# Softmax exponentials over pairs of score chunks in an 8-core attention and gated-FFN block

## The chip, the cores and the metric

The kernel runs on all eight cores of one Trainium2 chip. Each core computes one of eight batch elements, with the same program and the same weights, and no data passes between cores. The metric is the device time of the slowest core, in microseconds (us). An engine is TensorE (PE), VectorE (DVE), ScalarE (ACT), GpSimd (POOL) or SyncE (SP).

## What is computed

```python
# S = E = 2048; 16 heads of 128; 4 key/value heads; INTER = 5632; 8 batch elements
xn = layernorm(x)
q, k, v = xn @ Wq.T, xn @ Wk.T, xn @ Wv.T         # per head; rms-norm and rotary on q, k
Rq, Rk = xn @ Wrq.T, xn @ Wrk.T                   # 12 heads of rank 32
bias = einsum('bhsr,bhtr->bhst', Rq, Rk)
sym = bias[:, :4]; sym = (sym + sym.transpose(0, 1, 3, 2)) * 0.5
bias = concat([sym, bias[:, 4:]]) * graph_scale   # heads 12 to 15: zero
scores = q @ k.T / sqrt(128) + bias               # causal mask
attn = softmax(scores); s = (attn @ v) @ Wo.T
g = silu(down(silu(gate(xn) * gate_s) * (up(xn) * up_s)) * down_s)
y = x + s * g
```

## The kernel before

The kernel is a row of blocks: layer norm and transposes, the projections, the gated FFN (the longest part), attention, the output projection, and the final product. Within a block each engine has its own instruction list in program order, and they meet at semaphores only.

The change lies in attention, the blocks `p4g0` to `p4g3`. Query rows are cut into four groups g of 512. For each g, all 16 heads h are done one after the other. A head has nch = 4g + 4 chunks j of 128 key rows, with keys on the partitions: a chunk's scores are a 128x512 f32 tile that fills one PSUM bank. `sc_ps` has four such banks, used round and round (`ich` counts chunks over all heads of a group).

PE (lines 1053 to 1139). For chunk j it issues the score matmul (L1069), for h < 12 a bias matmul of 32 rows (L1076) and for h < 4 a second one (L1085). Then for j >= 3 it issues the output matmul of chunk j-3 (L1108: values times exponentials, accumulated in `o_ps`) and its sum matmul (L1113: a column of ones times the exponentials, in `sm_ps`). After the last chunk the remaining three chunks follow with no scores between (L1121, L1126). At j = 2 of the next head it broadcasts the reciprocal sums of the head before over the partitions (L1096). Before a chunk's scores it waits until the bank is free (`eEx` at least ich - 3), before an output matmul until that chunk's exponentials are there (`eEx`).

DVE. The last four chunks of each head (j >= 4g; all of them in group 0) get a causal mask added in PSUM (L1150), which raises `eMk`. After each head DVE multiplies the output with the broadcast reciprocal (L1157), and stands there until ACT has copied it; only then it takes the next head's masks.

ACT. One exponential for each chunk (L1177, from `sc_ps` to `ptb` in SBUF, raising `eEx`), after `eMk` for a masked chunk and `eC` for another. After the head's last output matmul it copies the sums (L1185), takes ln (L1187) and exp of minus that (L1190), waits for the broadcast and copies it to SBUF (L1195). The next head's exponentials stand behind all of this.

SP stores each head's output and loads the queries of a group at its start.

Of the kernel before, what the change touches and what calls it, by code (L numbers as in the profile page):

```python
# [11 lines left out]
AF = mybir.ActivationFunctionType  # L12
# [35 lines left out]
def build_program(taps=(), stop_after=None):  # L48
# [53 lines left out]
    with ExitStack() as L0:  # L102
# [792 lines left out]
        if go("p4"):  # L895
            with ExitStack() as SP:
# [9 lines left out]
                ptb = sb("p4_ptb", [128, 16 * 512], BF16)  # L906
# [8 lines left out]
                sc_ps = SP.enter_context(nc.psum_tensor("p4_sc", [128, 4 * 512], F32))  # L915
# [107 lines left out]
                eC = sem("eC"); eMk = sem("eMk"); eEx = sem("eEx"); eAV = sem("eAV")  # L1023
                eSm = sem("eSm"); eB2 = sem("eB2"); eBE = sem("eBE"); eNo = sem("eNo")
                eQl = sem("eQl"); eSp = sem("eSp")
                for g in range(NG):
                    nch = 4 * g + 4
                    with nc.Block(f"p4g{g}") as block:
                        base_eC = eC.v
                        base_eMk = eMk.v  # L1030
                        base_eEx = eEx.v
# [25 lines left out]
                        def _(tensor):  # L1057
                            tensor.wait_ge(eQl.h, eQl.v)
                            ich = 0
                            for h in range(NH):  # L1060
                                kv = h // 4
                                if h >= 2:
                                    tensor.wait_ge(eNo.h, base_eNo + h - 1)
                                hbase = ich
                                for j in range(nch):
                                    if ich >= 4:
                                        tensor.wait_ge(eEx.h, base_eEx + ich - 3)
                                    po = (ich % 4) * 512
                                    last = tensor.matmul(  # L1069
                                        sc_ps[:, po:po + 512],  # L1070
                                        kfm[:, kv * S + j * 128: kv * S + (j + 1) * 128],
# [30 lines left out]
                                        eB2.inc()  # L1102
                                    if j >= 3:
                                        jj = j - 3
                                        tensor.wait_ge(eEx.h, base_eEx + hbase + jj + 1)
                                        if jj == 0 and h >= 1:
                                            tensor.wait_ge(eSm.h, base_eSm + h)
                                        tensor.matmul(  # L1108
                                            o_ps[:, (h % 2) * 512:(h % 2) * 512 + 512],
                                            vsb[:, jj * 512 + kv * 128: jj * 512 + (kv + 1) * 128],  # L1110
                                            ptb[:, jj * 512:(jj + 1) * 512],
                                            start=(jj == 0), stop=False)
                                        tensor.matmul(  # L1113
                                            sm_ps[0:1, 0:512],
                                            onesc[:, :], ptb[:, jj * 512:(jj + 1) * 512],
                                            start=(jj == 0), stop=False)
                                for jj in range(max(0, nch - 3), nch):
                                    tensor.wait_ge(eEx.h, base_eEx + hbase + jj + 1)
                                    if jj == 0 and h >= 1:
                                        tensor.wait_ge(eSm.h, base_eSm + h)  # L1120
                                    mm = tensor.matmul(  # L1121
                                        o_ps[:, (h % 2) * 512:(h % 2) * 512 + 512],
                                        vsb[:, jj * 512 + kv * 128: jj * 512 + (kv + 1) * 128],
                                        ptb[:, jj * 512:(jj + 1) * 512],
                                        start=(jj == 0), stop=(jj == nch - 1))
                                    mm2 = tensor.matmul(  # L1126
                                        sm_ps[0:1, 0:512],
                                        onesc[:, :], ptb[:, jj * 512:(jj + 1) * 512],
                                        start=(jj == 0), stop=(jj == nch - 1))
                                if True:  # L1130
                                    mm2.then_inc(eAV.h, 1)
                                    eAV.inc()
                            tensor.wait_ge(eSm.h, base_eSm + NH)
                            mm = tensor.matmul(
                                rb_ps[:, 0:512], onesr[:, :],
# [5 lines left out]
                        @block.vector  # L1141
                        def _(vector):
                            ich = 0
                            for h in range(NH):
                                for j in range(nch):
                                    if j >= 4 * g:
                                        vector.wait_ge(eC.h, base_eC + ich + 1)
                                        po = (ich % 4) * 512
                                        k = j - 4 * g
                                        vector.tensor_tensor(  # L1150
                                            sc_ps[:, po:po + 512], sc_ps[:, po:po + 512],
                                            masks[:, k * 512:(k + 1) * 512], ALU.add
                                        ).then_inc(eMk.h, 1)
                                        eMk.inc()
                                    ich += 1
                                vector.wait_ge(eBE.h, base_eBE + h + 1)
                                vector.tensor_tensor(  # L1157
                                    ogs[:, h * 512:(h + 1) * 512],
                                    o_ps[:, (h % 2) * 512:(h % 2) * 512 + 512],
                                    rb_sb[:, (h % 2) * 512:(h % 2) * 512 + 512],  # L1160
                                    ALU.mult).then_inc(eNo.h, 1)
                                eNo.inc()

                        @block.scalar
                        def _(scalar):
                            ich = 0
                            nmk = 0
                            for h in range(NH):
                                for j in range(nch):
                                    po = (ich % 4) * 512  # L1170
                                    if j >= 4 * g:
                                        nmk += 1
                                        scalar.wait_ge(eMk.h, base_eMk + nmk)
                                    else:
                                        scalar.wait_ge(eC.h, base_eC + ich + 1)
                                    col = 4 * h + g
                                    scalar.activation(  # L1177
                                        ptb[:, j * 512:(j + 1) * 512],
                                        sc_ps[:, po:po + 512], AF.Exp,
                                        bias=bneg_b[:, col:col + 1]).then_inc(eEx.h, 1)  # L1180
                                    eEx.inc()
                                    ich += 1
                                scalar.wait_ge(eAV.h, base_eAV + h + 1)
                                so = (h % 2) * 512
                                scalar.copy(sums_sb[0:1, so:so + 512], sm_ps[0:1, 0:512])  # L1185
# [254 lines left out]
```

## Time and profile before

| | us |
|---|---|
| median of 2 runs | 5041.47 (5031.93 to 5051.0) |
| profiled execution | 5088.04 |
| its span, slowest core (core 4) | 5086.5 |
| spans of cores 0 to 3 | 4997.1 to 5021.4 |
| spans of cores 4 to 7 | 5049.4 to 5086.5 |
| attention on core 4, first score matmul to last broadcast | about 3250 to 4680 |

The page gives for each engine its busy time and its share of the span, and for each group of instructions (line, engine, operation, tiles) the count, the busy time, the mean duration and the idle time of the engine just before. The chain of work that ended last, on the page, follows only some 4% of the span here and doesn't reach attention, so the reading goes by groups, waits, windows and the order of instructions in single heads. PE's durations in a row overlap (a matmul's row is longer than the distance to the next), so its pace is read from starts. "PEclk" is the clock granted to TensorE as a share of 2.4 GHz, averaged over the window; 0.50 is 1.2 GHz throughout.

### The profile page before, as it was taken

How to read it: one execution, taken by the hardware profiler on the slowest of the kernel's cores; microseconds unless marked ns; L12 is line 12 of the kernel's file. 1: busy time of each engine (PE TensorE's matmuls, PEld its weight loads, DVE VectorE, ACT ScalarE, POOL GpSimd, SP SyncE). 2: the span in 40 equal slices, each digit the busy share in tenths (PEclk: the TensorE clock that was granted, in tenths of full speed). 3: DMA queues.
4: the chain of work that ended last, by engine and by line, in shares of the span. 5: the costliest groups of instructions: out<-in, count | busy, mean ns of one | idle time of the engine just before them, and what ended most of it. 6: DMA issues, size and time to landing. Idle time of an engine off the chain costs nothing. (4 is left out here: it accounts for less than half of the span.)

```text
span 5086.5 us, 38770 instructions; the slowest of 8 cores (4997.1 to 5086.5 us)
## 1 busy us (share of the span) xinstructions
PE 4204.5 (83%) x15274; PEld 1504.6 (30%) x15274; DVE 809.7 (16%) x888; ACT 1006.8 (20%) x1310; POOL 316.0 (6%) x311
## 2 busy tenths in 40 slices
PE   2666577778999999889999989579989989997983
PEld 1222122223444444334444434111111111111433
DVE  7032233331000000001000000121211110011005
ACT  2120122220000000000000000243433343334112
POOL 0000000001111110011111100000000000000000
PEclk9978777778988899999999999655565565557996
DMA  3202412116766654467787444300000000001448
GB/s 133 46 5 25 103 27 31 27 23 71 75 67 62 63 61 77 79 75 75 78 79 76 62 79 75 111 13 22 9 22 5 5 22 3 5 4 51 59 70 290
DMA packets 546947, 287.86 MB, mean 57 GB/s; under 512 B 456787, under 2 KB 528468, under 8 KB 539732
## 3 DMA queue, kind: packets, MB, share of 16 engines
q0 software_dynamic: 498480, 162.55, 29.4%
q1 hardware_dynamic: 48292, 122.82, 7.0%
q8 instruction: 129, 2.11, 0.2%
q14 instruction: 46, 0.38, 0.0%
HBM read 397.53 MB, written 50.33 MB: 88 GB/s over the span
## 5 line engine op out<-in xcount | busy, mean ns | idle before, releaser
L856 PE MATMUL p_dps<-p_hfm,p_dwb 128*128 128x512 bf16 x2816 | 629.3, 387 | 79.7 <-ACT p_gout L874 59.5
L784 PE MATMUL p_gps<-xn_fm,p_gwb 128*128 128x512 bf16 x2816 | 661.7, 396 | 37.2 <-DMA p_uwb<-wu 37.2
L791 PE MATMUL p_ups<-xn_fm,p_uwb 128*128 128x512 bf16 x2816 | 658.3, 395 | 0.0
L1177 ACT ACTIVATE p_ptb<-p_sc,st_bnegb 128x512 bf16<-128x512 f32 x640 | 421.0, 690 | 532.8 <-DVE p_sc L1150 296.3
L856 PEld LDWEIGHTS p_dps<-p_hfm,p_dwb 128*128 128x128 bf16 x2816 | 279.2, 99 | 429.9 <-issue 113.4
L784 PEld LDWEIGHTS p_gps<-xn_fm,p_gwb 128*128 128x128 bf16 x2816 | 284.7, 101 | 400.3 <-issue 159.9
L791 PEld LDWEIGHTS p_ups<-xn_fm,p_uwb 128*128 128x128 bf16 x2816 | 283.8, 101 | 359.9 <-issue 118.1
L1069 PE MATMUL p_sc<-p_qg,p_kfm 128*128 128x512 bf16 x640 | 340.2, 540 | 46.4 <-DMA p_qg<-sp_q 46.4
L817 DVE SCALAR_TENSOR_TENSOR p_hfm<-p_ups,c_ups,p_sg 128x1024 bf16<-128x1024 f32 x88 | 113.0, 1284 | 1567.7 <-ACT p_sg L806 1567.7
L806 ACT ACTIVATE p_sg<-p_gps,c_gates 128x1024 f32<-128x1024 f32 x88 | 98.0, 1114 | 1160.8 <-PE p_ups L791 1160.8
L1108 PE MATMUL p_o<-p_ptb,p_vsb 128*128 128x512 bf16 x448 | 255.7, 571 | 62.6 <-ACT p_ptb L1177 62.4
L670 PE MATMUL p_qps<-xn_fm,p_wbuf 128*128 128x512 bf16 x1024 | 262.8, 422 | 39.1 <-DMA p_wbuf<-wq 39.1
L1150 DVE TENSOR_TENSOR p_sc<-p_sc,p_masks 128x512 f32<-128x512 f32 x256 | 174.4, 698 | 733.5 <-PE p_sc L1076 363.0
L1076 PE MATMUL p_sc<-p_rqs,p_rku 32*128 32x512 bf16 x480 | 269.8, 562 | 0.0
L1240 PE MATMUL p_sps<-p_osb,p_wob 128*128 128x512 bf16 x1024 | 223.2, 381 | 35.7 <-DMA p_wob<-wo 35.7
L1113 PE MATMUL p_sm<-p_ptb,c_onesc 128*1 128x512 bf16 x448 | 247.0, 551 | 0.0
L766 POOL DMA_DIRECT2D p_gwb<-wg x88 | 100.8, 1145 | 1187.4 <-PE p_ups L791 1060.6
L670 PEld LDWEIGHTS p_qps<-xn_fm,p_wbuf 128*128 128x128 bf16 x1024 | 106.7, 107 | 206.2 <-issue 113.6
L1069 PEld LDWEIGHTS p_sc<-p_qg,p_kfm 128*128 128x128 bf16 x640 | 63.3, 101 | 336.4 <-issue 334.8
L1240 PEld LDWEIGHTS p_sps<-p_osb,p_wob 128*128 128x128 bf16 x1024 | 100.6, 98 | 159.1 <-issue 39.7
L637 PE MATMUL p_rot<-p_rsrow,c_onesr 1*128 1x512 f32 x128 | 79.4, 748 | 79.8 <-ACT p_rsrow L730 79.8
L874 ACT ACTIVATE p_gout<-p_dps,c_downs 128x1024 bf16<-128x1024 f32 x32 | 34.1, 1111 | 509.5 <-PE p_dps L856 475.7
(135 smaller groups left out, 2453.2 us busy)
## 6 DMA issues: line engine op xcount, KB each, us to landing
p_gwb<-wg POOLq DMA_DIRECT2D x88, 512.0 KB, 6.3
p_uwb<-wu POOLq DMA_DIRECT2D x88, 512.0 KB, 8.1
p_dwb<-wd POOLq DMA_DIRECT2D x88, 512.0 KB, 5.9
p_xt<-x SPq DMA_DIRECT2D x32, 1024.0 KB, 7.1
y<-p_outb SPq DMA_DIRECT2D x16, 1024.0 KB, 10.7
p_wbuf<-wq POOLq DMA_DIRECT2D x16, 512.0 KB, 6.2
sp_q<-p_qout SPq DMA_DIRECT2D x64, 128.0 KB, 1.8
sp_g<-p_gout SPq DMA_DIRECT2D x32, 256.0 KB, 2.8
```

Source lines behind the costliest of these rows:

```text
L670: mm = tensor.matmul(qps[:, po + q4 * 512:po + (q4 + 1) * 512], wv_[:, ec * 128:(ec + 1) * 128], xn_cols(ec, hh * 1024 + q4 * 512, 512), s ...
L784: tensor.matmul(gps[:, po + q4 * 512:po + (q4 + 1) * 512], gw_[:, ec * 128:(ec + 1) * 128], xn_cols(ec, hh * 1024 + q4 * 512, 512), start= ...
L791: mm = tensor.matmul(ups[:, po + q4 * 512:po + (q4 + 1) * 512], uw_[:, ec * 128:(ec + 1) * 128], xn_cols(ec, hh * 1024 + q4 * 512, 512), s ...
L817: vector.scalar_tensor_tensor(hfm[:, ic * 1024:(ic + 1) * 1024], ups[:, po:po + 1024], ups_c[:, ic:ic + 1], sg[:, po:po + 1024], ALU.mult, ...
L856: mm = tensor.matmul(dps[:, oc4 * 1024 + q4 * 512: oc4 * 1024 + (q4 + 1) * 512], wv_[:, oc4 * 128:(oc4 + 1) * 128], hfm[:, ic * 1024 + q4 ...
L1069: last = tensor.matmul(sc_ps[:, po:po + 512], kfm[:, kv * S + j * 128: kv * S + (j + 1) * 128], qg[:, h * 512:(h + 1) * 512], start=True, ...
L1076: last = tensor.matmul(sc_ps[:, po:po + 512], rku[l * 32:(l + 1) * 32, oc * S + j * 128: oc * S + (j + 1) * 128], rqs[l * 32:(l + 1) * 32, ...
L1108: tensor.matmul(o_ps[:, (h % 2) * 512:(h % 2) * 512 + 512], vsb[:, jj * 512 + kv * 128: jj * 512 + (kv + 1) * 128], ptb[:, jj * 512:(jj + ...
L1113: tensor.matmul(sm_ps[0:1, 0:512], onesc[:, :], ptb[:, jj * 512:(jj + 1) * 512], start=(jj == 0), stop=False)
L1150: vector.tensor_tensor(sc_ps[:, po:po + 512], sc_ps[:, po:po + 512], masks[:, k * 512:(k + 1) * 512], ALU.add).then_inc(eMk.h, 1)
L1177: scalar.activation(ptb[:, j * 512:(j + 1) * 512], sc_ps[:, po:po + 512], AF.Exp, bias=bneg_b[:, col:col + 1]).then_inc(eEx.h, 1)
L1240: mm = tensor.matmul(sps[:, po + q4 * 512:po + (q4 + 1) * 512], wv_[:, ec * 128:(ec + 1) * 128], osb[:, ec * S + q4 * 512: ec * S + (q4 + ...
```

## The change

Chunks 2p and 2p + 1 of a head form a pair, in two neighbouring banks of `sc_ps`. ACT takes one exponential over both banks (1024 columns) and raises `eEx` once a pair. For a pair with masked chunks it waits for both masks, and in all cases for the scores of both chunks. PE waits for a free pair of banks at even chunks only, and before an output matmul it waits for the pair that the chunk is in. The masks' addresses follow. nch and 4g are even, so that a pair is either all masked or not at all. The chunks of scores, the masks, the output and sum matmuls and their order stay as they are.

```diff
@@ -1062,10 +1062,12 @@
                                 hbase = ich
+                                pbase = ich // 2
                                 for j in range(nch):
-                                    if ich >= 4:
-                                        tensor.wait_ge(eEx.h, base_eEx + ich - 3)
-                                    po = (ich % 4) * 512
+                                    pr = ich // 2
+                                    if pr >= 2 and ich % 2 == 0:
+                                        tensor.wait_ge(eEx.h, base_eEx + pr - 1)
+                                    po = (pr % 2) * 1024 + (ich % 2) * 512
                                     last = tensor.matmul(
@@ -1102,7 +1104,7 @@
                                     if j >= 3:
                                         jj = j - 3
-                                        tensor.wait_ge(eEx.h, base_eEx + hbase + jj + 1)
+                                        tensor.wait_ge(eEx.h, base_eEx + pbase + jj // 2 + 1)
@@ -1115,7 +1117,7 @@
                                 for jj in range(max(0, nch - 3), nch):
-                                    tensor.wait_ge(eEx.h, base_eEx + hbase + jj + 1)
+                                    tensor.wait_ge(eEx.h, base_eEx + pbase + jj // 2 + 1)
@@ -1145,7 +1146,7 @@
-                                        po = (ich % 4) * 512
+                                        po = ((ich // 2) % 2) * 1024 + (ich % 2) * 512
@@ -1166,20 +1167,21 @@
                             for h in range(NH):
-                                for j in range(nch):
-                                    po = (ich % 4) * 512
-                                    if j >= 4 * g:
-                                        nmk += 1
+                                for p in range(nch // 2):
+                                    j0, j1 = 2 * p, 2 * p + 1
+                                    nb = sum(1 for j_ in (j0, j1) if j_ >= 4 * g)
+                                    nmk += nb
+                                    if nb:
                                         scalar.wait_ge(eMk.h, base_eMk + nmk)
-                                    else:
-                                        scalar.wait_ge(eC.h, base_eC + ich + 1)
+                                    scalar.wait_ge(eC.h, base_eC + ich + 2)
+                                    po = ((ich // 2) % 2) * 1024
                                     col = 4 * h + g
                                     scalar.activation(
-                                        ptb[:, j * 512:(j + 1) * 512],
-                                        sc_ps[:, po:po + 512], AF.Exp,
+                                        ptb[:, j0 * 512:(j0 + 2) * 512],
+                                        sc_ps[:, po:po + 1024], AF.Exp,
                                         bias=bneg_b[:, col:col + 1]).then_inc(eEx.h, 1)
                                     eEx.inc()
-                                    ich += 1
+                                    ich += 2
```

## Rows read from the trace of the kernel before

**Rows 1.** The page: busy time and share of the span by engine.

```profile
span 5086.5 us, 38770 instructions; the slowest of 8 cores (4997.1 to 5086.5 us)
PE 4204.5 (83%) x15274; PEld 1504.6 (30%) x15274; DVE 809.7 (16%) x888; ACT 1006.8 (20%) x1310; POOL 316.0 (6%) x311
```

**Rows 2.** The page, groups: exps and masks; count, busy, mean ns, idle before.

```profile
L1177 ACT ACTIVATE p_ptb<-p_sc,st_bnegb 128x512 bf16<-128x512 f32 x640 | 421.0, 690 | 532.8 <-DVE p_sc L1150 296.3
...
L1150 DVE TENSOR_TENSOR p_sc<-p_sc,p_masks 128x512 f32<-128x512 f32 x256 | 174.4, 698 | 733.5 <-PE p_sc L1076 363.0
```

**Rows 3.** The page, groups: a ScalarE activation of 1024 columns in the FFN.

```profile
L806 ACT ACTIVATE p_sg<-p_gps,c_gates 128x1024 f32<-128x1024 f32 x88 | 98.0, 1114 | 1160.8 <-PE p_ups L791 1160.8
```

**Rows 4.** Waits, 3150 to 4700 us: us in total, times, longest.

```profile
PE p_o L1108 <- ACT p_ptb L1177: 62.4, 55, 2.7
```

**Rows 5.** Instructions in time, group 0 head 1: start, us, engine, line.

```profile
3264.82 2.48 DVE L1150 TENSOR_TENSOR p_sc<-p_sc,p_masks 128x512 f32<-128x512 f32 x4
...
3265.60 2.48 ACT L1177 ACTIVATE p_ptb<-p_sc,st_bnegb 128x512 bf16<-128x512 f32 x4 [1.50 <-DVE p_sc L1150]
...
3266.55 0.59 PE L1108 MATMUL p_o<-p_ptb,p_vsb 128*128 128x512 bf16 x1 [2.26 <-ACT p_ptb L1177]
```

**Rows 6.** Instructions in time, the end of a slow head (group 3, head 9).

```profile
4526.15 0.69 ACT L1177 ACTIVATE p_ptb<-p_sc,st_bnegb 128x512 bf16<-128x512 f32 x1 [1.44 <-DVE p_sc L1150]
...
4526.23 0.61 PE L1121 MATMUL p_o<-p_ptb,p_vsb 128*128 128x512 bf16 x1
...
4527.28 0.61 PE L1121 MATMUL p_o<-p_ptb,p_vsb 128*128 128x512 bf16 x1
...
4529.39 0.39 PE L1069 MATMUL p_sc<-p_qg,p_kfm 128*128 128x512 bf16 x1
```

**Rows 7.** Instructions in time, the end of a fast head (group 3, head 13).

```profile
4634.62 0.69 ACT L1177 ACTIVATE p_ptb<-p_sc,st_bnegb 128x512 bf16<-128x512 f32 x1 [0.16 <-DVE p_sc L1150]
...
4636.31 0.69 ACT L1177 ACTIVATE p_ptb<-p_sc,st_bnegb 128x512 bf16<-128x512 f32 x1 [0.16 <-DVE p_sc L1150]
...
4635.25 0.38 PE L1108 MATMUL p_o<-p_ptb,p_vsb 128*128 128x512 bf16 x1
...
4636.49 0.39 PE L1121 MATMUL p_o<-p_ptb,p_vsb 128*128 128x512 bf16 x1
```

**Rows 8.** Windows (single heads; heads 1 to 11): us, busy by engine, PEclk, DMA.

```profile
3462.62:3484.16 21.54, 21.52 (x44) 3.66 (x43) 3.49 (x5) 7.49 (x12) 0.00 (x0) 0.50 0.02 7
3595.24:3614.49 19.25, 18.77 (x35) 3.60 (x35) 3.49 (x5) 7.49 (x12) 0.00 (x0) 0.50 0.02 7
3794.14:3825.89 31.75, 31.73 (x63) 5.29 (x63) 3.49 (x5) 10.24 (x16) 0.00 (x0) 0.50 0.02 5
4046.93:4074.41 27.48, 27.04 (x51) 4.98 (x51) 3.49 (x5) 10.25 (x16) 0.00 (x0) 0.50 0.01 5
4278.21:4320.34 42.13, 41.94 (x83) 6.92 (x83) 3.49 (x5) 12.99 (x20) 0.00 (x0) 0.50 0.01 4
4493.24:4529.39 36.15, 35.53 (x68) 6.51 (x67) 3.49 (x5) 12.99 (x20) 0.00 (x0) 0.50 0.01 4
3462.62:3667.10 204.48, 197.86 (x399) 37.44 (x398) 38.41 (x55) 82.42 (x132) 0.00 (x0) 0.57 0.02 7
3765.20:4074.41 309.21, 304.17 (x587) 55.47 (x587) 38.40 (x55) 112.66 (x176) 0.00 (x0) 0.52 0.02 5
4196.40:4598.12 401.72, 394.82 (x775) 71.54 (x774) 38.40 (x55) 142.90 (x220) 0.00 (x0) 0.53 0.01 4
4529.39:4563.77 34.38, 33.64 (x68) 6.35 (x67) 3.49 (x5) 13.00 (x20) 0.00 (x0) 0.55 0.01 5
4617.91:4637.76 19.85, 17.20 (x52) 3.67 (x51) 3.49 (x5) 12.99 (x20) 0.00 (x0) 0.83 0.02 7
3370.36:3382.41 12.05, 10.01 (x19) 1.93 (x19) 3.09 (x5) 4.90 (x8) 0.00 (x0) 0.50 0.03 11
3338.17:3348.62 10.45, 8.13 (x19) 1.77 (x19) 3.09 (x5) 4.90 (x8) 0.00 (x0) 0.67 0.04 14
```

More of the change, by code:

```diff
@@ L1129, in _ @@
                                         start=(jj == 0), stop=(jj == nch - 1))
-                                if True:
-                                    mm2.then_inc(eAV.h, 1)
-                                    eAV.inc()
+                                mm2.then_inc(eAV.h, 1)
+                                eAV.inc()
                             tensor.wait_ge(eSm.h, base_eSm + NH)
```

## The prediction

> **What bounds the kernel now.** I began with the page's busy times: TensorE (PE) is busy 83% of the 5086.5 us span and ScalarE (ACT) 20% [rows 1]. The edit touches only the attention stage, so the question is who waits for whom in there. The groups of instructions give 640 exponentials (exps) of 690 ns, with ACT idle 532.8 us just before them, and 256 mask additions on VectorE (DVE) of 698 ns, with DVE idle 733.5 us before them [rows 2]: both are fed by PE and have room. PE in turn waits for exps 62.4 us in 55 places, about one for each of the 64 (group g, head h) rounds, always at the round's first output matmul, L1108 [rows 4]. There ACT has just done the chain between heads (sums, ln, exp, copy of the broadcast), and the exps of the new head stand behind it. So PE sets the length of attention, with a short ACT or DVE chain exposed at each head's start. PE's own pace has two levels. In the windows of single heads the granted clock is 0.50 in some, the lower level (1.2 GHz), and in others more [rows 8]: in a slow head an output and a sum matmul take 1.05 us together (4526.23 to 4527.28) [rows 6], in a fast one 0.62 (half of 4635.25 to 4636.49) [rows 7].
>
> **Part 1: fewer exp instructions.** 640 of 690 ns become 320 of twice the width. The trace has no exp of 1024 elements, but another function of that width, also out of PSUM and with a per-partition operand, takes 1114 ns [rows 3]. An exp of 512 costs 690, so the doubling costs about 0.43 us, and I take 1.12 us for a pair; the bounds are 1.11 (that row) and 1.38 (two exps, no gain), and I stay at the row's end, as it differs in the function alone. At 1.38 each of the 109 places of parts 2 and 3 would cost 0.26 us more, 28 us. ACT saves 320 x (1.38 - 1.12) = 83 us of work. I cost that at nothing: ACT is idle 532.8 us before exps, and where PE waits, it waits for the first exp, not for a queue of them. If ACT were the bound, these 83 us would come off the time (a rival, below).
>
> **Part 2: the head's first output matmul waits for a pair.** L1108 for chunk 0 now needs the exp over chunks 0 and 1. Chunk 1's scores are long there, since PE has issued chunks 2 and 3 before it; in groups 1 to 3 the loss is the longer exp alone, 0.427 us, in heads 1 to 15: 45 x 0.43 = 19.4 us. (The few heads that show no wait now I take to be at its edge; were they 0.4 us away from it, 2 us would be saved.) Heads 0 have nothing of a head before them on ACT and keep slack. In group 0 every chunk is masked: four masks go in 2.48 us, 0.62 each, from 3264.82, the first exp starts at 3265.60 and PE goes on at 3266.55 [rows 5]. The pair must wait for the second mask, 0.62 us more, and then runs 0.43 longer: 1.05 us in 15 heads, 15.8 us. The second pair could start at 3267.46 and be there at 3268.84, when PE comes to chunk 2 at the earliest at 3267.60 + 1.24 (two chunks at 0.62): no more is lost.
>
> **Part 3: the head's last chunks.** The last four chunks are masked in all groups, and chunk nch-2 now waits for the mask of chunk nch-1 and a 1.12 us exp. *Slow heads:* the last exp starts at 4526.15 [rows 6]. The pair would end at 4527.27, and release takes 0.26 us (exp start 3265.60 + 0.69 to 3266.55 at PE [rows 5]): 4527.53, when PE comes to chunk nch-2 at 4527.28. A hole of 0.25 us in 36 heads (h < 12, groups 1 to 3) and in head 0 of group 0, which has the same order: 9.2 us. *Fast heads* (h >= 12, no bias matmuls): the exps of 4634.62 and 4636.31 become pair starts. Pair A arrives at 4634.62 + 1.12 + 0.26 = 4636.00 against 4635.25, pair B at 4637.69 against 4636.49 [rows 7]: holes of 0.75 and then 0.45, together 1.20 us, in 12 heads: 14.4 us. Nothing behind covers it: the sums copy, ln, exp, broadcast and the next head's wait all start from the last of these matmuls. In the unmasked middle of such a head a pair is there sooner than pair A by the mask (698 ns and its release, some 0.8 us) [rows 2]: against the 0.75 us late of A it just fits. A further wait on ACT (eMk and then eC) I cost at nothing; at 0.05 us a masked pair on the path it is 3 us.
>
> Parts 2 and 3 are 19.4 + 15.8 + 9.2 + 14.4 = 58.8 us. What is freed: PE needs a bank pair free only at even chunks, and it had already waited for that pair at an output matmul, so nothing is lost or won there. DVE, SP and the DMAs keep their order.
>
> **Part 4: the clock.** Slow heads of groups 1 to 3 differ: a head whose granted clock stays at 0.50 takes 36.15 us in group 3, one with 0.55 takes 34.38 [rows 8]. The extra comes from short fast stretches, and those of h < 12 begin just after the head's closing run: the output and sum matmuls of the last four chunks with no scores between and no hole (4526.23 to 4529.39 [rows 6], the last of them and the next head's first score matmul being the border: 0.39 us instead of 0.61). Part 3 puts its 0.25 us hole in the middle of that run. At stake, as all-slow heads less what the stretches took: group 1: 3 x 21.54 + 8 x 19.25 - 204.48 = 14.1; group 2: 3 x 31.75 + 8 x 27.48 - 309.21 = 5.9; group 3: 3 x 42.13 + 8 x 36.15 - 401.72 = 13.9 us [rows 8]; 33.9 together. That the run is sensitive is seen in group 2, where the stretch of heads 1 to 11 has 0.52 [rows 8], most of its heads 0.50, though they have the same run without a hole: it only just suffices. I take nine tenths as lost, 30.5 us; bounds 0 and 33.9. In group 0 the run stays whole, but heads grow by 1.05 us and the rises fall where they may; a slow head there is 12.05, a risen one 10.45 [rows 8]; three heads lost, 3 x 1.6 = 4.8, bounds -5 and 16.
>
> PE is busy 35.53 us of the 36.15 us head and its clock is still 0.50 [rows 8]. The Trainium skill, "TensorE: Matmul & The Clock Gate", section "Why this matters for your kernels", says that steady activity brings the full clock and only long idle gaps take it away; by that the small holes would cost no clock and the sum would stop at 58.8 us (rival A). The row speaks against it, since a head with next to no idle time is not at the full clock.
>
> **Sum.** 58.8 + 30.5 + 4.8 = 94.1 us. The profiled execution took 5088.04 around a span of 5086.5, and would take 5182; it stands 0.9% over the median of 5041.47 of two runs, whose time the same sum is put on: 5135.6, say 5136 us, 1.9% slower.
>
> **Rivals.**
> A: *the clock is not touched.* Only the waits of parts 2 and 3 count: 5041 + 59 = 5100, with bounds of the exp's length 5090 to 5112. For it: the hole is 0.25 us in a run of over 4 us. Against: most heads of group 2 fail to rise even without one.
> B: *slower by over 2%: the fast heads lose their clock too.* Heads h >= 12 run at 0.83 [rows 8] and have most to lose: a chunk of three matmuls takes 0.845 us (half of the 1.69 between the exps of 4634.62 and 4636.31 [rows 7]), and at the slow pace of 1.05 / 2 per matmul [rows 6] 1.58. For 16, 12 and 8 chunks, of which about three quarters, two thirds and half are fast, that is 9, 6 and 3 us a head, 72 us over 12 heads. The tail holes of 1.20 us come shortly before the idle time at the head's border (PE is busy 17.20 of 19.85 us [rows 8]). If they hold the clock low for a third of the fast part longer, 24 us are added: 5160. It decides from 7 us on, since 2% lies at 5142. Against: the clock already falls at these heads' borders, so it can mostly fall earlier, while PE waits anyway.
> C: *faster: ACT's 83 us are on the path*, 4958 us. By the Trainium skill, "ScalarE: Activation LUTs", section "Rules for kernel authors", each activation has a fixed part besides its length, which pairing halves. Against: ACT is idle before 640 exps for longer than it works on them [rows 2].
> D: *nothing*: PE comes later to all waits than I read and the slack takes the longer exps; 5041 within 15. Against: the 55 waits are there now.
>
> **Chances.** Forecast (5120 to 5155) 0.57; A 0.22; B 0.13; C 0.03; D 0.05. The range 5095 to 5165 leaves out C, D, a little of A, and the upper part of B, under 2 in 10. Two per cent, about what a measurement of this kernel can tell from no change, is 101 us, close above my sum: slower by over 2% takes B and four tenths of the forecast's case, 0.36; faster 0.03; within 2% 0.61.
>
> **What would show it.** In the profile after: 320 exps of about 1120 ns; PE's wait for exps at L1108 up from 62 to about 100 us; a new wait of L1121 for exps of 0.25 us in slow heads and 1.2 us (some of it still at L1108, where chunk nch-4 lies) in fast ones, 24 us in total; in groups 1 to 3 most heads below 12 at a granted clock of 0.50, at 36.8 us in group 3. If those heads still show 0.55, rival A is right. If heads h >= 12 fall well below 0.83, it is B. If L1121 has no wait at all, my release times are wrong and with them parts 3 and 4.

## The result, and the profile after

The kernel with pairs is slower by 1.1%: the ratio of its times to those of the kernel before is 1.0109, 95% interval [1.0074, 1.0143]. On the median of 5041.47 us shown at first that is 5096 us, with the interval 5079 to 5114; the medians of all executions, those of the first median included, are 5123.16 us (27 runs) against 5078.76 us (26 runs). The forecast was 5136 us, within 2%, in a range of 5095 to 5165. The measured value lies about 1 us inside the lower edge of the range, beside rival A (5100) and not beside the forecast. The ratio leaves executions out in which one die ran at a lower clock, and for the same reason the rows of after are those of core 4 (span 5077.3 us) and not of its slowest core. Only the page's two groups just below are of the slowest core.

The page's groups of after, the exps and the first output matmuls (count, busy us, mean ns, idle before, releaser):

```profile
L1179 ACT ACTIVATE p_ptb<-p_sc,st_bnegb 128x1024 bf16<-128x1024 f32 x320 | 352.0, 1115 | 643.8 <-DVE p_sc L1151 338.4
...
L1110 PE MATMUL p_o<-p_ptb,p_vsb 128*128 128x512 bf16 x448 | 255.1, 569 | 101.5 <-ACT p_ptb L1179 101.5
```

An exp of a pair takes 1115 ns, the predicted 1.12 us [rows 3], and ACT's work on exps falls from 421.0 [rows 2] to 352.0 us. PE's idle time before L1110 (the L1108 of before) is 101.5 us. The waits of core 4 (us in total, times, longest):

```profile
PE p_o L1110 <- ACT p_ptb L1179: 103.2, 73, 3.9
...
PE p_rb L1098 <- ACT p_recip L1192: 24.8, 30, 1.7
```

The wait at L1110 was 62.4 in 55 places [rows 4]; "about 100" was forecast. The wait at the broadcast (L1098) was 26.4 in 33 places before. The new wait at the head's end is there too, on core 4:

```profile
L1123 PE MATMUL p_o<-p_ptb,p_vsb 128*128 128x512 bf16 x192 | 106.7, 556 | 9.2 <-ACT p_ptb L1179 5.3
```

The four groups of attention on core 4, from the first score matmul of one group to that of the next (the last ends where ScalarE starts to copy the last broadcast), first before, then after. The columns are those of rows 8: length, then PE busy, PE's weight loads, DVE, ACT and POOL busy, granted clock, DMA.

```profile
3250.20:3442.20 192.00, 137.38 (x288) 27.96 (x289) 49.87 (x80) 79.83 (x129) 0.00 (x0) 0.62 0.07 22
3442.20:3734.90 292.70, 262.43 (x545) 49.81 (x545) 55.86 (x80) 121.47 (x193) 0.00 (x0) 0.59 0.05 15
3734.90:4155.60 420.70, 391.12 (x801) 72.35 (x801) 55.86 (x80) 165.46 (x257) 0.00 (x0) 0.57 0.03 10
4155.60:4680.70 525.10, 505.50 (x1056) 92.97 (x1056) 55.17 (x79) 208.86 (x320) 0.00 (x0) 0.58 0.01 4
```

```profile
3182.40:3397.70 215.30, 146.54 (x288) 28.77 (x289) 49.87 (x80) 75.56 (x97) 0.00 (x0) 0.56 0.06 20
3397.70:3702.10 304.40, 263.24 (x544) 50.29 (x544) 55.85 (x80) 108.11 (x129) 0.00 (x0) 0.60 0.04 14
3702.10:4131.40 429.30, 386.25 (x801) 72.00 (x801) 55.86 (x80) 143.85 (x161) 0.00 (x0) 0.59 0.03 10
4131.40:4669.20 537.80, 508.63 (x1056) 93.97 (x1056) 55.16 (x79) 178.83 (x193) 0.00 (x0) 0.58 0.01 4
```

Group 0 grows by 23 us and its granted clock falls from 0.62 to 0.56; the others grow by 12, 9 and 13 us at a clock that hardly moves (0.59, 0.57, 0.58 to 0.60, 0.59, 0.58). Attention as a whole grows by 56 us, about the whole difference (1.1% of 5041.47 is 55 us).

These rows also split the 56 us. PE's idle time is a row's length less its PE busy time: it grows by 14.1, 10.9, 13.5 and 9.6 us, 48 us in all. PE's busy time, for the same matmuls, grows by 8 us: 9.2 in group 0, and next to nothing net (0.8, -4.9 and 3.1) in the other three.

The attention stage can be cut out of each profile in this way, on all eight cores. It is steadier than the kernel's time: before, its length is 1428 to 1435 us over the cores (1430.5 on core 4), after 1484 to 1495. The experiments are read by it first. Each row below is one profiled execution, the mean over its eight cores, in us, with the granted clock of groups 0 to 3. How well a row repeats is seen in groups that an edit leaves alone: group 0 takes 191.8 to 193.1 us in the five kernels e1, e2, e4, e5 and e9 that do not touch it. For the reordered kernels, from e7 on, it is worse; e11 and e12 are the same program.

| kernel | group 0 | 1 | 2 | 3 | attention | clock, groups 0 to 3 |
|---|---|---|---|---|---|---|
| before | 193.1 | 292.4 | 421.3 | 525.1 | 1432.0 | 0.605 0.596 0.567 0.580 |
| after | 214.6 | 307.5 | 429.1 | 537.5 | 1488.7 | 0.569 0.590 0.588 0.581 |
| e1 tail pairs | 193.1 | 298.1 | 424.9 | 531.3 | 1447.4 | 0.604 0.600 0.574 0.580 |
| e2 start pairs | 192.4 | 302.1 | 423.8 | 531.2 | 1449.4 | 0.603 0.584 0.580 0.577 |
| e3 group 0 pairs | 215.1 | 293.5 | 421.3 | 524.2 | 1454.1 | 0.560 0.595 0.567 0.581 |
| e4 inner pairs | 192.6 | 292.4 | 420.2 | 525.5 | 1430.7 | 0.606 0.596 0.569 0.578 |
| e5 wide hole | 191.8 | 318.5 | 439.8 | 550.4 | 1500.6 | 0.609 0.556 0.560 0.559 |
| e6 delay, no pairs | 213.0 | 294.2 | 421.1 | 524.7 | 1453.0 | 0.562 0.594 0.565 0.584 |
| e9 small hole | 192.1 | 299.7 | 427.1 | 531.1 | 1450.1 | 0.608 0.601 0.573 0.584 |
| e10 exps early | 157.8 | 279.6 | 401.8 | 503.5 | 1342.7 | 0.618 0.610 0.592 0.598 |
| e7 full order, single | 181.0 | 245.2 | 351.4 | 419.7 | 1197.2 | 0.527 0.738 0.712 0.767 |
| e8 full order, pairs | 185.3 | 244.9 | 375.7 | 460.2 | 1266.0 | 0.518 0.796 0.673 0.699 |
| e11 e7, group 0 mended | 143.6 | 249.1 | 355.3 | 450.8 | 1198.7 | 0.685 0.718 0.702 0.696 |
| e12 e11 again | 144.3 | 236.6 | 350.8 | 423.9 | 1155.6 | 0.679 0.772 0.714 0.755 |

### The profile page after: what moved, and what is told of

It reads as the page before. It is cut to its first block and busy times, and to the rows that moved or that the text cites. A ratio compares the mean times of both kernels' runs of the same rounds, so it can differ in the third digit from the quotient of the medians.

```text
span 5156.0 us, 37946 instructions; the slowest of 8 cores (5057.6 to 5156.0 us)
## 1 busy us (share of the span) xinstructions
PE 4228.1 (82%) x15274; PEld 1507.6 (29%) x15274; DVE 809.7 (16%) x888; ACT 937.8 (18%) x990; POOL 315.3 (6%) x311
## 5 line engine op out<-in xcount | busy, mean ns | idle before, releaser
L784 PE MATMUL p_gps<-xn_fm,p_gwb 128*128 128x512 bf16 x2816 | 630.2, 382 | 33.7 <-DMA p_uwb<-wu 33.7
L791 PE MATMUL p_ups<-xn_fm,p_uwb 128*128 128x512 bf16 x2816 | 626.7, 381 | 0.0
L1179 ACT ACTIVATE p_ptb<-p_sc,st_bnegb 128x1024 bf16<-128x1024 f32 x320 | 352.0, 1115 | 643.8 <-DVE p_sc L1151 338.4
L1110 PE MATMUL p_o<-p_ptb,p_vsb 128*128 128x512 bf16 x448 | 255.1, 569 | 101.5 <-ACT p_ptb L1179 101.5
L670 PE MATMUL p_qps<-xn_fm,p_wbuf 128*128 128x512 bf16 x1024 | 293.6, 458 | 37.0 <-DMA p_wbuf<-wq 37.0
L637 PE MATMUL p_rot<-p_rsrow,c_onesr 1*128 1x512 f32 x128 | 112.1, 1024 | 79.7 <-ACT p_rsrow L730 79.7
L1110 PEld LDWEIGHTS p_o<-p_ptb,p_vsb 128*128 128x128 bf16 x448 | 45.8, 102 | 302.2 <-issue 302.2
```

The lines of the kernel that those rows point to most:

```text
L670: mm = tensor.matmul(qps[:, po + q4 * 512:po + (q4 + 1) * 512], wv_[:, ec * 128:(ec + 1) * 128], xn_cols(ec, hh * 1024 + q4 * 512, 512), s ...
L784: tensor.matmul(gps[:, po + q4 * 512:po + (q4 + 1) * 512], gw_[:, ec * 128:(ec + 1) * 128], xn_cols(ec, hh * 1024 + q4 * 512, 512), start= ...
L791: mm = tensor.matmul(ups[:, po + q4 * 512:po + (q4 + 1) * 512], uw_[:, ec * 128:(ec + 1) * 128], xn_cols(ec, hh * 1024 + q4 * 512, 512), s ...
L1110: tensor.matmul(o_ps[:, (h % 2) * 512:(h % 2) * 512 + 512], vsb[:, jj * 512 + kv * 128: jj * 512 + (kv + 1) * 128], ptb[:, jj * 512:(jj + ...
L1179: scalar.activation(ptb[:, j0 * 512:(j0 + 2) * 512], sc_ps[:, po:po + 1024], AF.Exp, bias=bneg_b[:, col:col + 1]).then_inc(eEx.h, 1)
```

## The experiments

The prediction had four parts: ACT's saving is worth nothing; the head's start waits longer; the head's end gets a hole; the hole takes fast stretches of TensorE's clock away. The theory to test was the whole, and the rival was A, the waits alone.

### Where the 56 us come from: e1 to e4

All four are the kernel before with a rule for which chunks are paired, one of these four lines each; the semaphore counts follow units (a pair or a single chunk) instead of chunks.

```diff
+def PAIRED(g, p):          # p: pair of chunks 2p, 2p + 1 of a head in group g
+    return g >= 1 and p >= 2 * g        # e1_tail
+    return g >= 1 and p < 2 * g         # e2_start
+    return g == 0                       # e3_group0
+    return 1 <= p < 2 * g               # e4_inner
```

**e1, the last four chunks.**

> Pairs only for the last four, masked chunks of each head in groups 1 to 3; all others single, group 0 as before. If holes in the closing run take the fast stretches away (the prediction's part 4), the time rises by 9 + 14 + 30 = 53 us and the heads below 12 of groups 1 to 3 stay at a granted clock of 0.50. If only the waits count, it rises by 9 + 14 = 23 us, and the mean granted clock of heads 1 to 11 stays at 0.57, 0.52 and 0.53 in the three groups, as before.

Time ratio 1.0057 [1.0003, 1.0112]; attention grows by 15.4 us. The granted clock of heads 4 to 11 on core 4 in groups 1, 2 and 3:

```profile
3449.30:3593.20 143.90, 137.91 (x273) 26.93 (x273) 27.90 (x40) 55.74 (x81) 0.00 (x0) 0.57 0.02 8
3786.50:4004.80 218.30, 213.32 (x401) 40.22 (x401) 27.91 (x40) 77.70 (x112) 0.00 (x0) 0.52 0.02 5
4251.70:4531.80 280.10, 274.20 (x529) 51.64 (x529) 27.91 (x40) 99.69 (x144) 0.00 (x0) 0.54 0.01 4
```

The same eight heads before:

```profile
3525.20:3667.30 142.10, 136.12 (x273) 26.77 (x273) 27.93 (x40) 59.98 (x97) 0.00 (x0) 0.58 0.02 8
3855.50:4074.60 219.10, 215.02 (x401) 40.03 (x401) 27.93 (x40) 81.97 (x129) 0.00 (x0) 0.51 0.02 5
4320.50:4598.30 277.80, 271.77 (x529) 51.04 (x529) 27.93 (x40) 103.95 (x161) 0.00 (x0) 0.54 0.01 4
```

So the fast stretches stay, and the forecast's 30.5 us don't come. Even the waits are worth less than the 23.6 us that the forecast's part 3 had for them.

**e2, the unmasked chunks with the first pair.**

> Pairs only for the unmasked chunks of groups 1 to 3, the first pair among them; masked chunks single. The wait of PE at each head's first output matmul grows by 0.43 us in heads 1 to 15: 45 x 0.43 = 19 us, no wait at the head's end. If the longer exps move fast stretches too, it lies over 25 us.

Ratio 1.0046 [1.001, 1.0081]; attention grows by 17.4 us, close to the 19.4 us of part 2. By group it is 9.7, 2.5 and 6.1 us where part 2 has 6.5 for each: the clock moves by a few us either way in a group (0.596 to 0.584, 0.567 to 0.580, 0.580 to 0.577) and cancels in the sum.

**e3, group 0 alone.**

> Pairs in group 0 only. Waits alone: 15 x 1.05 = 16 us, all in group 0. If longer heads also lose fast stretches there, 20 to 30 us, and group 0's mean granted clock falls below the 0.62 of before.

Ratio 1.0062 [1.0009, 1.0115]; group 0 grows by 22.0 us, the other three stay within 2 us. Group 0's clock falls from 0.605 to 0.560. On core 4 PE's idle time in group 0 grows by 12 us (66.8 against 54.6) out of 22.4: the wait at the first output matmul grows as predicted, and the one at the broadcast shrinks a little. The rest, some 10 us, is clock.

**e4, inner pairs.**

> Pairs only for unmasked chunks other than the first two: 144 of 320 pairs, none at a head's start or end. ScalarE does 144 x 0.26 = 37 us less work. If ScalarE's work is off the path, as the prediction says, the time stays within 5 us; if fewer exps are worth something, it falls, by up to 37 us.

Ratio 0.9966 [0.9923, 1.0009]; attention 1430.7 against 1432.0 us. ACT's exps on core 4 (page columns):

```profile
L1193 ACT ACTIVATE p_ptb<-p_sc,st_bnegb 128x512 bf16<-128x512 f32 x352 | 232.9, 688 | 284.3 <-DVE p_sc L1166 284.2
L1193 ACT ACTIVATE p_ptb<-p_sc,st_bnegb 128x1024 bf16<-128x1024 f32 x144 | 160.9, 1118 | 280.6 <-PE p_sc L1092 149.7 <-PE p_sc L1101 100.1 <-PE p_sc L1085 30.8
```

Busy time falls by 421 - 232.9 - 160.9 = 27 us and the time does not follow: ACT's work is off the path, as part 1 said. Rival C is out. The measured 27 us is under the 37 expected, since back-to-back exps overlap a little in the rows: 352 times 688 ns is 242 us, and their busy time 232.9.

The three sums: 15.4 + 17.4 + 22.1 = 54.9 us, against 56.7 for all pairs. The places add up, and nearly nothing is left for an effect between them.

### Does a hole take the clock: e5 and e9

e1 had the hole but not the loss. Either such holes never cost clock, or this one was too small. So the hole was made wider, with a ScalarE copy ahead of each head's last pair, on top of e1. The kernels e5, e6 and e9 were executed once each (5098.51, 5077.4 and 5050.71 us), so they have no ratio and are read by the attention stage alone.

```diff
+    if g >= 1 and j == nch - 2:
+        scalar.copy(actpad[:, 0:N], masks[:, 0:N])   # N = 512 in e5, 8 in e9; nobody reads actpad
```

> As the tail pairs alone, with one more ScalarE copy of 512 columns (some 0.5 us on that engine) ahead of each head's last exponential in groups 1 to 3, whose result nobody reads. The hole in the closing run grows from 0.18 to about 0.7 us. If holes of any such size leave the fast stretches where they are, attention grows by 48 x 0.5 = 24 us over the tail pairs' 1447 us, to 1471. If only the smallness of the hole saved them, heads 4 to 11 fall to a granted clock near 0.50 in all three groups and attention comes to 1490 or more.

The same windows, heads 4 to 11 of groups 1, 2 and 3 on core 4, and below them PE at the hole of one such head:

```profile
3457.60:3614.70 157.10, 149.01 (x273) 27.95 (x273) 27.93 (x40) 59.83 (x88) 0.00 (x0) 0.50 0.02 7
3816.50:4041.70 225.20, 217.11 (x401) 40.17 (x401) 27.93 (x40) 81.85 (x120) 0.00 (x0) 0.50 0.02 5
4297.50:4590.80 293.30, 285.21 (x529) 52.39 (x529) 27.93 (x40) 103.83 (x153) 0.00 (x0) 0.50 0.01 4
```

```profile
4514.20 0.58 PE L1143 MATMUL p_sm<-p_ptb,c_onesc 128*1 128x512 bf16 x1
4515.35 0.59 PE L1138 MATMUL p_o<-p_ptb,p_vsb 128*128 128x512 bf16 x1 [0.57 <-ACT p_ptb L1196]
```

From the sum matmul's start to the next output matmul's it is 1.15 us, where a run without a hole has 0.52: the hole is 0.63 us. Not one fast stretch is left in heads 1 to 11 of groups 1 to 3, on any core; heads 12 to 15 keep theirs. Attention is 1500.6 us, 53 over e1, of which the wider hole itself is at most 48 x 0.51 = 24. The other 29 us are clock. A longer head alone is not the cause: a slow head of after is also some 0.6 us longer than before (0.18 at its end, 0.43 at its start), and its heads keep fast stretches (0.53, 0.55 and 0.52 in these windows, shown below). Part 4's mechanism exists, then, and its price is about the 30 us that were forecast for it; the change only doesn't reach it.

> As the tail pairs alone, with a ScalarE copy of 8 columns ahead of each head's last exponential in groups 1 to 3: the hole in the closing run goes from 0.18 to about 0.3 us, little over the 0.25 of the prediction. If the prediction's part 4 failed only because its hole was read 0.07 us too large, the fast stretches of heads 1 to 11 are gone (granted clock 0.50 there) and attention comes to about 1480 us. If a wider hole is needed to lose them, attention grows by 48 x 0.12 = 6 us over the tail pairs, to 1453, at the clock of before.

The copy of 8 columns takes 198 ns but starts 0.10 us ahead of the exp, and the hole came out at 0.21 us and not at 0.3 (0.73 us from start to start, less 0.52). Attention is 1450.1 us, 2.7 over e1, with the clocks of e1 in heads 4 to 11 of groups 1, 2 and 3:

```profile
3439.30:3584.00 144.70, 138.29 (x273) 26.85 (x273) 27.92 (x40) 56.49 (x88) 0.00 (x0) 0.57 0.02 8
3776.00:3994.90 218.90, 213.28 (x401) 39.96 (x401) 27.92 (x40) 78.42 (x120) 0.00 (x0) 0.52 0.02 5
4244.20:4525.10 280.90, 273.69 (x529) 51.33 (x529) 27.92 (x40) 100.46 (x152) 0.00 (x0) 0.54 0.01 4
```

So holes of 0.12 (e1), 0.18 (after) and 0.21 us (e9) leave the fast stretches, and one of 0.63 us removes them all. These widths hold for nearly every slow head on all cores (start to start 0.64, 0.69, 0.73 and 1.15 us in the middle, against 0.52 before). Where between these the change comes wasn't measured; the 0.25 us that the prediction worked with is not among the widths tried.

### Group 0's clock: e6

> No pairs at all; in group 0 a ScalarE copy of 1024 columns, whose result nobody reads, stands before the first exponential of heads 1 to 15, some 0.95 us. If group 0's loss with pairs (22 us for 16 us of waits) is the later start and what it does to the clock, this kernel loses the same without pairs: group 0 grows from 193 to 213 us or more and its granted clock falls from 0.61 to about 0.56. If pairs do it in another way, group 0 grows by 14 us at an unchanged clock.

```diff
+    if g == 0 and h >= 1 and j == 0:
+        scalar.copy(actpad[:, 0:1024], masks[:, 0:1024])   # single exps throughout
```

Group 0 and its heads 4 to 11 on core 4:

```profile
3213.00:3424.40 211.40, 144.90 (x288) 28.32 (x289) 49.87 (x80) 93.14 (x144) 0.00 (x0) 0.57 0.06 20
...
3262.60:3362.80 100.20, 75.50 (x145) 15.16 (x145) 24.73 (x40) 46.25 (x72) 0.00 (x0) 0.55 0.03 11
```

Over eight cores group 0 takes 213.0 us at 0.562, with pairs alone (e3) 215.1 at 0.560. A plain delay of the first exp gives nearly the same time and the same lower clock. The loss in group 0 is the later start of PE's output matmuls and what follows from it; some 2 of the 22 us are left for the pairing itself.

### Taking the waits away: e7, e8, e10, e11, e12

The waits at the heads' starts were there in the kernel before as well. Four kernels (e12 is e11 again) take them out by order alone. The full reordering, in outline:

```diff
 # ScalarE, after the head's exps
   wait eAV(h); copy sums -> eSc
+  exp(head h + 1, chunk 0)
   ln; exp(-x) -> eSm
+  exp(head h + 1, chunks 1, 2, 3)
   wait eB2(h); copy broadcast -> eBE
 # PE, head h + 1
-  broadcast of h after the scores of chunk 2
+  broadcast of h after the output and sum matmul of chunk 1
-  before the first output matmul: wait eSm (reciprocal)
+  before the first output matmul: wait eSc (sums copied)
 # VectorE, group 0
-  masks of h; normalise h
+  masks of h + 1, chunks 0 to 3, ahead of normalise h
```

> The kernel before with another order, no pairs: ScalarE takes the next head's first exponential right after the sums copy and its chunks 1 to 3 before it waits for the broadcast; PE broadcasts after chunk 1's output matmuls and waits for the sums copy, not for the reciprocal, before it reuses the sums bank; in group 0 VectorE masks the next head's four chunks before it normalises. If head starts are what PE waits for, most of its 62 us of waits at the first output matmul and 27 us at the broadcast go: attention 50 to 80 us shorter, 4960 to 4990 us.

Ratio 0.9525 [0.9445, 0.9606], median 4813.22 us. Attention is 1197 us: 235 less, where PE's waits in heads on core 4 were 62.4 us at the first output matmul and 26.4 at the broadcast. Waits of core 4, then heads 4 to 11 of groups 0 to 3:

```profile
PE p_o L1116 <- ACT p_ptb L1206: 20.9, 29, 1.1
```

```profile
3210.20:3294.20 84.00, 84.00 (x145) 16.21 (x145) 27.93 (x40) 38.41 (x64) 0.00 (x0) 0.50 0.04 13
3425.60:3546.00 120.40, 120.40 (x273) 26.53 (x273) 25.95 (x40) 58.73 (x97) 0.00 (x0) 0.69 0.03 9
3716.40:3882.70 166.30, 166.30 (x401) 38.24 (x401) 27.93 (x40) 80.19 (x128) 0.00 (x0) 0.73 0.02 7
4112.80:4316.30 203.50, 203.50 (x529) 49.36 (x529) 27.93 (x40) 101.93 (x160) 0.00 (x0) 0.80 0.02 6
```

PE doesn't pause in these heads any more, and in groups 1 to 3 the clock goes from 0.58, 0.51, 0.54 to 0.69, 0.73, 0.80. Over the whole of attention on core 4, PE's idle time falls from 134 to 69 us, while its busy time, for the same matmuls, falls from 1296 to 1154: the larger part of the gain is clock. Group 0 is another matter: busy 84.00 of 84.00 us and a clock of 0.50.

> The same new order with pairs throughout. The holes at the heads' ends stay (15 us of e1), and the first output matmul waits 0.43 us longer wherever it still waits: 15 to 40 us slower than the same order with single chunks. If pairs become free or a gain once the order is mended, it is equal or faster.

Ratio 0.9661 [0.9544, 0.9778]; attention 1266 us, 69 more than with single chunks. In the old order it was 57. The loss is in groups 2 and 3 (24 and 41 us), where the mean clock is 0.67 and 0.70 against 0.71 and 0.77. That pairs cost more in this order isn't shown: two executions of one reordered program differ by 43 us in attention (e11 and e12 below).

> The kernel before with one change of order: ScalarE takes the next head's chunks 0 to 3 after the reciprocal and before it waits for the broadcast, and VectorE masks them in group 0 before it normalises; PE's order is untouched. If the whole gain of the new order (attention 1197 instead of 1432 us) comes from PE's wait at the first output matmul, it is had here too. If PE's waits at the broadcast and the low-rate stretch there matter for the clock, this one falls short: 60 us of waits less, attention at 1340 to 1380 us, and the fast heads' clock below that of the full reordering.

Here the exps go early, after the reciprocal, and VectorE's masks with them, while PE's order is that of before. Ratio 0.9896 [0.974, 1.0053], too wide for the time to tell; attention is 1343 us, 89 less than before. On core 4 the wait at the first output matmul has gone altogether, the wait at the broadcast stands (26.4 us in 30 places), and heads 4 to 11 of groups 1 to 3 are nearly at the old clock:

```profile
3397.40:3534.70 137.30, 135.48 (x273) 26.68 (x273) 27.91 (x40) 59.70 (x96) 0.00 (x0) 0.59 0.02 8
3717.20:3925.80 208.60, 207.38 (x401) 39.37 (x401) 27.92 (x40) 81.86 (x129) 0.00 (x0) 0.54 0.02 5
4144.80:4418.80 274.00, 272.88 (x529) 51.30 (x529) 27.92 (x40) 103.83 (x161) 0.00 (x0) 0.54 0.01 4
```

PE's idle time on core 4 is 75 us, nearly the 69 of e7, but its busy time 1249 against 1154. So almost all that e7 gains over e10 is clock, and it belongs to what e10 leaves out of the full reordering: the moved broadcast, the sums semaphore, or the first exp ahead of ln. The three weren't separated.

> The full reordering with single chunks, but in group 0 the broadcast stands ahead of the head's first output matmul, so that the four output and sum matmuls follow each other unbroken, as before the change. Group 0 stayed at a clock of 0.50 to 0.55 in the full reordering, where the broadcast stands inside that run. If this is why, group 0's clock rises to 0.6 or more and it takes 165 to 175 us instead of 181. If PE's longer wait for the reciprocal eats it, group 0 stays at 180 or more.

Group 0 falls from 181.0 to 143.6 us and its clock rises from 0.527 to 0.685, more than was expected. In e7 the broadcast stood inside group 0's run of output and sum matmuls; here it stands ahead of the run. The edit does a second thing in group 0, though: ScalarE takes all four early exps after the reciprocal, where e7 takes the first one right after the sums copy. PE doesn't pause in e7's heads 4 to 11 of group 0, so ScalarE's order hardly reaches it there, which speaks for the broadcast's place as the cause. No run changes that place alone; e10, at 0.618, has both. e11 has no ratio, as its executions are too few for an interval. The sum over all groups stayed at 1199 us, because group 3 came out at 451 us.

> The same kernel as the full reordering with group 0's broadcast moved, run again with more rounds, since its first run had too few undisturbed executions for an interval and its group 3 took 451 us against 420 in the full reordering, though the two have the same order there. If that was the clock's chance, group 3 comes out between 400 and 450 us here and the time at 4760 to 4830 us, 4 to 6% under the kernel before. If the move in group 0 costs group 3 its clock in some way, group 3 stays at 450 us again.

The second execution of the same order has group 0 at 144.3 and group 3 at 423.9 us, attention at 1155.6 us. Group 3's difference was chance of the clock: with this order a group's length differs by tens of microseconds from one execution to the next. Ratio 0.954 [0.9486, 0.9595]. So mending group 0 shows in the stage (37 us in both executions) but not in the kernel's time against e7's 0.9525. Either reordering beats the kernel before by 4 to 5.5%.

## Why the prediction was right or wrong

**The number first.** Measured were 55 us of the 94.1 that the sum has, and 5096 lies inside the range of 5095 to 5165 by luck: its own interval, 5079 to 5114, crosses the edge. On core 4 the forecast's 58.8 us of waits came as 48 us of PE's idle time, and its 35.3 us of clock as 8.

**Part 1 was right.** 1115 ns for a pair, and e4 shows ACT's saving is worth nothing.

**Part 2 was right in groups 1 to 3** (e2: 17.4 us for a predicted 19.4), and the waits in group 0 are the predicted ones; PE's wait at the first output matmul rose by 41 us, of which 35.2 were part 2's and the rest the first hole of the fast heads. Head by head the middle value rises by 1.06 us in group 0 and by 0.43 in the slow and 0.42 in the fast heads of the others, as part 2 has it.

**Part 3 had the right places and too large a size in the slow heads.** The end of one, group 3 head 7, in after:

```profile
4435.51 1.11 ACT L1179 ACTIVATE p_ptb<-p_sc,st_bnegb 128x1024 bf16<-128x1024 f32 x1 [3.14 <-DVE p_sc L1151]
...
4436.07 0.58 PE L1128 MATMUL p_sm<-p_ptb,c_onesc 128*1 128x512 bf16 x1
4436.77 0.58 PE L1123 MATMUL p_o<-p_ptb,p_vsb 128*128 128x512 bf16 x1
```

The exp ends at 4436.62 and PE starts 0.15 us later, not 0.26. The release time was read at a head's first output matmul and taken for this one. How long PE had stood idle is not what sets it: L1110 below comes 0.15 us after its exp with 0.53 us of idle time. But the first output matmul of heads 1 to 15 waits for a second semaphore (`eSm`), and it comes 0.25 us after its exp in most of them, while in head 0 of group 0, without that second wait, it comes after 0.15. The hole is 0.18 us (0.70 from start to start, less 0.52). In fast heads:

```profile
4640.03 1.11 ACT L1179 ACTIVATE p_ptb<-p_sc,st_bnegb 128x1024 bf16<-128x1024 f32 x1 [1.43 <-PE p_sc L1071]
...
4641.29 0.38 PE L1110 MATMUL p_o<-p_ptb,p_vsb 128*128 128x512 bf16 x1 [0.53 <-ACT p_ptb L1179]
...
4642.98 0.38 PE L1123 MATMUL p_o<-p_ptb,p_vsb 128*128 128x512 bf16 x1 [0.38 <-ACT p_ptb L1179]
```

L1110 would have come 0.23 us after its scores at 4640.38, at 4640.61, as before: 0.68 us late; L1123 is 0.45 later than the 0.62 of two matmuls after 4641.91. Together 1.13 for a predicted 1.20. Yet fast heads lost less than their waits: heads 12 to 15 of the three groups are 12.6 us longer in after (means over the cores, up to the last sum matmul), for 12 x (1.13 + 0.43) = 18.7 us of waits, because their granted clock rose from 0.73, 0.81, 0.84 to 0.83, 0.83, 0.89.

**The further wait on ACT does cost.** The exp of a masked pair starts 0.15 us after the end of its second mask in after and 0.09 in e1, whose exps wait for the masks alone, and this holds for the pairs of all heads and cores. It is also the difference between the hole of 0.18 us in after and of 0.12 in e1. The prediction put it at nothing, with 3 us as the price at 0.05 us a pair; 0.06 us at the 63 places is 4 us. The sum of e1 to e3 falls short of after by 2 us, which is too little to test it.

**Part 4 is the step that failed.** Of the 94.1 us, 30.5 were fast stretches lost in groups 1 to 3, and they aren't lost: heads 4 to 11 of these groups in after (core 4):

```profile
3478.00:3631.00 153.00, 143.85 (x273) 27.38 (x273) 27.93 (x40) 53.30 (x64) 0.00 (x0) 0.53 0.02 7
3827.60:4044.70 217.10, 205.98 (x401) 39.01 (x401) 27.93 (x40) 71.12 (x81) 0.00 (x0) 0.55 0.02 5
4295.30:4582.20 286.90, 277.88 (x529) 51.53 (x529) 27.93 (x40) 88.94 (x97) 0.00 (x0) 0.52 0.01 4
```

They go down in groups 1 and 3 (0.58 to 0.53, 0.54 to 0.52) and up in group 2 (0.51 to 0.55), which the prediction took for the proof that the closing run "only just suffices". In group 3 these heads were to stay at 0.50 and 36.8 us; they take 35.4 us at 0.54 and 36.3 at 0.51 by turns. Group 2 doesn't prove what it was taken for: in e2, where the closing run is whole, its heads 4 to 11 also rise to 0.54 on core 4 with a start that is 0.43 us later. So something besides the run decides there, the head's length or where its wait lies; which of them isn't shown. All in all the clock took next to nothing in groups 1 to 3: on core 4 they grew by 33 us, and PE's idle time in them by 34. The waits as worked out come to 36 x 0.18 + 12 x 1.13 + 45 x 0.43 = 39 us, and over eight cores the groups grew by 35.3 (sum of the table). The hole's direction was right, as e5 shows, but the dose was put at nine tenths of the full loss for a hole of 0.25 us, from no row that had a hole in it; a bound from 0 to 33.9 and the middle of it would have been all that the trace gave.

**Group 0's clock** was taken at 4.8 us. Over eight cores, 21.5 us of growth less the 15.8 of part 2 is 5.7; by the rows of core 4, PE's busy time in group 0 grew by 9.2. The direction and the order of size were a good guess and no more: e6 confirms the mechanism (a later start, in whatever way), not the number.

**The rivals.** A named the right time, 5100, for a reason that is half right: holes up to 0.21 us leave the fast stretches, one of 0.63 us takes them all, and in group 0 no hole at all but a longer wait lowers the clock. (Its bounds of 5090 to 5112 don't follow from the exp's length: 1.11 and 1.38 us at 109 places give 5099 and 5128.) Beside A stood the Trainium skill's "TensorE: Matmul & The Clock Gate", section "Why this matters for your kernels", by which steady activity brings the full clock and only long idle gaps take it away. The runs don't bear it out here: the 0.63 us of e5 are far shorter than the idle stretches that the section warns of and keep the clock at 0.50, and e7's group 0 is at 0.50 with PE busy 84.00 of 84.00 us. B did not come; the fast heads' clock rose. C and D are out by e4 and by the waits.

## What to carry to other kernels

An engine that is idle most of the stage is not made faster by fewer, larger instructions; what counts is what its successor waits for, and a larger unit delays that by its extra length at each place where the first part alone would do: here the start and the end of each head. Look there first, before counting the instructions saved. And where TensorE's granted clock is below its full level, short waits have a second price or none, which can't be read from the waits; an experiment that widens the wait on purpose is cheap and tells which, and taking the waits out by order may give back several times their length (235 us of attention in e7, for 65 us less idle time on core 4).

## What the runs showed of the hardware that I had not expected

- The lower clock goes with full occupation as well as with waiting. In e7 group 0's heads 4 to 11 keep PE busy 84.00 of 84.00 us at 0.50, in groups 1 to 3 all of the time at 0.69 to 0.80.
- A hole of 0.63 us in a run of eight matmuls at a head's end, once in 18.5 to 42.6 us, leaves no fast stretch in heads 1 to 11 of groups 1 to 3 on any of the eight cores (clock exactly 0.50 in e5), while with 0.21 us (e9) they keep 0.57, 0.52 and 0.54 on core 4.
- With the broadcast matmul (a single row, 2.07 us at the low clock) moved ahead of group 0's closing run, and with it the first exp behind the reciprocal, the clock of the group goes from 0.527 to 0.685 and its time from 181.0 to 143.6 us (e7 to e11; 0.679 and 144.3 us in e12).
- A second semaphore wait behind the one that ends last shows in the start: 0.15 instead of 0.09 us from the last mask's end to the exp (after against e1), and at a head's first output matmul 0.25 instead of 0.15 us from the exp's end, though the latter was not taken out by a run of its own.
- With the reordering and its higher mean clock the cores differ more: attention is 1428 to 1435 us over them before, and 1147 to 1225 us in e7.
